# A decoder layer on eight cores: hidden scaling moved from GpSimd to VectorE, the up-weight half swap moved to the fp32 pass, and new instruction orders

## The chip, the cores and the metric

The kernel runs on the eight cores of one Trainium2 chip. Each core works on one batch element by itself; nothing is exchanged between cores. The time is in device microseconds, that of the slowest core of a run. Before the change it is 97.72 us, the median of three runs (97.26 to 98.32).

## The reference

One batch element is x, 512 tokens by 256 features, with a context of 512 rows by 256. Three blocks follow one another, each with a residual:

```
x = x + attention(layernorm(x))      # 16 heads of 16; scores squared, causal:
                                     #   o = (A @ v) / (sum(A) + 1e-5), A = (q k / 4)^2 masked; then @ Wo
x = x + mix(layernorm(x))            # h = x @ ctx^T; (gelu(h) * h) @ ctx
x = x + ffn(layernorm(x))            # h = quant_rows(x) @ quant_weights(w1); 3-tap depthwise convolution
                                     #   over tokens, + bias; silu; quant_rows(h) @ quant_weights(w2)

def act_quant(x):                    # by token
    scale = 127.0 / clip(max(abs(x), axis=-1), 1e-05);  return clip(round(x * scale), -128, 127) / scale
def weight_quant(w):                 # by whole matrix: -1, 0 or 1, times the mean of |w|
    scale = 1.0 / clip(mean(abs(w)), 1e-05);            return clip(round(w * scale), -1, 1) / scale
```

The feature width is 256 and the hidden width 1024. (The chunked scan of the attention with its squared feature map is the same sum as the masked squared scores.)

## The kernel before

Tokens lie in four tiles of 128 (t = 0 to 3), hidden features in eight blocks of 128, written as two halves of four blocks (h = 0, 1). The code is one block per engine; each engine's queue is a list of calls of small helper functions, written out by hand in one order, and each helper waits on semaphores by count. So an instruction that waits holds back everything behind it in its engine's list. PSUM has eight banks; the bank number is an argument of the calls, and TensorE's calls carry as extra arguments the semaphore counts that tell that the bank is free. Most of the program is fp32; the products of the feed-forward block are bf16.

**Opening.** SyncE issues all loads (from L266): x tile 0, the query and key weights in two halves, x tile 1, x tiles 2 and 3, w_v; then it waits for w_v (L275) and issues w_up (1 MB, into `act_out`, which serves as `w_raw`), w_o, the two forms of the context, the convolution's taps and bias, and w_down (1 MB). TensorE multiplies a matrix of ones (`keep_warm`, L1020) until the first norm is there. `heads_outside_dims` (L317 on GpSimd, L423 on ScalarE) reorders the query and key weights. 

**Attention.** For each tile: `norm1_transpose` (L1014), `project` to q and k and `values_of` (all L1009), `split_heads` (L692, VectorE), `scores` (L1060), `square` (L445, ScalarE, two halves per chunk), `mask` on the diagonal chunk (L330, GpSimd), `sum_values` (L1079), `oT_copy`, `o_rows` (L1088), `invert_denominator` and `divide`, `onT_transpose`, `wo_product`, `add_attention` (L759). There are ten chunks (t, j) of scores; a ring of five buffers holds their squares.

**Context mix.** `norm` (L676) and `norm2_transpose`, `context_up` (L1009), `gelu` (L473), `gate` (L765), `context_down` (L1126), `add_mix` (L770).

**Norms.** `stats` (L668) and `moments` (L672) on VectorE, `var_eps` (L296) and `rstd` (L301, a power) on GpSimd, `norm` on VectorE. The third norm is only centred (`centre3`); its row maximum is floored by `row_floor_square` (L307) and `row_floor` (L312) of GpSimd, and `row_clip`, `row_scale`, `round_rows` and `quantised_rows` make the bf16 rows.

**Weights.** For each of w_up (w = 0) and w_down (w = 1): `sum_weights` (L700 on VectorE for w_up, L478 on ScalarE for w_down), `weights_total` (L1049, one product with ones), `weight_mean`, `scale_weights` (L715 on VectorE, L485 on ScalarE), which multiplies and adds 12582912 so that fp32 rounds to an integer, `cap_weights` (L723), which caps at 1 and writes bf16, and `floor_up` (L732, L737) or `floor_down` (L743), which floors at -1. For the up weights the floor also swaps the two 64-column halves of every odd block, which `convolve` needs (`SWAPPED`): it does so in six instructions. Those that read the result wait until `quantise_up` has counted `UP_STEPS` = 8.

**Feed-forward.** `xqT_transpose` (L1139, L1140), `ffn_up` (L1009), `up_scaled` (L802, VectorE, undoes the scale), `convolve` (L1168) with tap diagonals that GpSimd builds (`tap_diagonals`, L342, eight of them), in windows w = 0 to 3 over the tokens, `silu` (L523). The last stage needs each token's largest hidden value. Tiles 0 and 1 get it by `block_max` (L809), `max_rows` (L1191), `token_max` (L814), `token_clip` (L826), `token_inverse` (L831); the inverse is spread over the partitions by `spread_hidden_scales` (L1196) and `s2B_copy` (L542); `scale_hidden` multiplies the half tile and `round_hidden` (L857) rounds it to bf16 in `hq`. Of its four half tiles, GpSimd scales the three of `POOL_SCALED` (L322) and VectorE (1, 1) (L847). Tiles 2 and 3 are instead transposed to rows (`hidden_rows`, L1178), reduced (`hidden_max`, L818), clipped (L824), quantised on ScalarE with `row_quant_factor` (L835, `row_quantise`, L530), transposed back (`rows_transposed_back`, L1185) and rounded by `rows_back`, on VectorE for the first half (L840) and on ScalarE for the second (L536). `ffn_down` (L1208) and `finish` (L863) end each tile, and SyncE stores it (L289).

## Time and profile before

| what | us |
|---|---|
| median of three runs | 97.72 |
| the profiled execution | 96.82 |
| its span, first to last instruction, slowest core | 95.1 |
| spans of the eight cores | 93.9 to 95.1 |
| VectorE busy | 58.5 |
| ScalarE busy | 58.0 |
| GpSimd busy | 34.2 |
| shares of the last chain: TensorE, DMA, VectorE | 65%, 14%, 13% |

The profile is of one execution, on its slowest core. Busy shares are means over stages with different limits, so each step of the change has to be read in its own stretch of the timeline. The chain that ended last is followed back from the last instruction: at each step to what released it, or to the instruction before it on its engine. In a timeline row an entry in square brackets is idle time of that engine ahead of the row, with what ended it; a row without brackets followed without idle time. Neighbouring instructions of one kind are merged in it, with their count.

### The profile page before, as it was taken

To read this page: it belongs to the slowest core of one execution; us is meant where nothing else is said; L and a number is where in the kernel's file an instruction comes from. 1 tells how busy PE (TensorE), PEld (TensorE's weight loads), DVE (VectorE), ACT (ScalarE), POOL (GpSimd) and SP (SyncE) were. 2 spreads that over 40 slices of the span, in tenths; PEclk is the share of its full clock that TensorE was granted. 3 is DMA by queue.
4 is the path that set the end of the run, shared out by engine and by line. 5 is a ranking of instruction groups with operands and counts; after the bars stand their busy time and mean duration, and the time that the engine had idled before them with its cause. 6 is when DMAs were issued, how large, how long until landed. Compare 5 with 4: busy or idle time off the path is not lost.

```text
span 95.1 us, 3090 instructions; the slowest of 8 cores (93.9 to 95.1 us)
## 1 busy us (share of the span) xinstructions
PE 88.4 (93%) x1280; PEld 74.0 (78%) x1280; DVE 58.5 (62%) x142; ACT 58.0 (61%) x115; POOL 34.2 (36%) x70
## 2 busy tenths in 40 slices
PE   4999999699999999999999999999999999975980
PEld 4998798579767696786968999789898888753860
DVE  1317440988992133475644138987799986999860
ACT  6025384938799498985965363045978576805940
POOL 6754644615996000920700300844060004910000
PEclk9999999999999999999999999999999999999998
DMA  2993198998000000000000000000000000000033
GB/s 57 143 235 116 38 336 166 343 289 275 9 0 7 3 0 7 0 7 0 3 0 7 0 0 0 7 0 0 0 7 7 0 7 0 7 0 0 0 110 110
DMA packets 4541, 5.46 MB, mean 57 GB/s; under 512 B 688, under 2 KB 3760, under 8 KB 4528
## 3 DMA queue, kind: packets, MB, share of 16 engines
q1 hardware_dynamic: 4528, 5.27, 20.2%
q8 instruction: 10, 0.16, 0.7%
q14 instruction: 3, 0.02, 0.1%
HBM read 4.75 MB, written 0.52 MB: 55 GB/s over the span
## 4 chain that ended last, share of the span: by engine, by line
PE 65%; DMA 14%; DVE 13%; SPq 2%; issue 1%; ACT 1%
PE psum L1009 20%; PE psum L1079 9%; PE psum L1060 9%; DMA act_out<-w_up 8%; PE psum L1126 8%; PE psum L1168 7%; DMA wv<-w_v 6%; PE psum L1014 3%; PE psum L1208 3%; DVE wsum L700 2%; PE psum L1088 2%; DVE hq L857 2%; PE psum L1185 2%; DVE am L809 2%; DVE mx L818 2%; DVE act_out L847 2%
## 5 line engine op out<-in xcount | busy, mean ns | idle before, releaser
L445 ACT ACTIVATE A<-psum 128x1024 f32<-128x1024 f32 x20 | 19.5, 1024 | 5.4 <-PE psum L1060 5.4
L330 POOL TENSOR_SCALAR_AFFINE_SELECT A<-A 128x1024 f32<-128x1024 f32 x8 | 8.6, 1092 | 11.2 <-ACT A L445 11.1
L1168 PE MATMUL psum<-hs,diags 64*64 64x128 f32 (+2 forms) x384 | 12.2, 273 | 0.0
L523 ACT ACTIVATE act_out<-psum,cb 128x128 f32<-128x128 f32 (+2 forms) x32 | 9.8, 370 | 3.3 <-PE psum L1168 3.2
L1060 PE MATMUL psum<-qT,kT 32*128 32x256 f32 x160 | 11.5, 400 | 0.0
L1168 PEld LDWEIGHTS psum<-hs,diags 64*64 64x64 f32 x384 | 10.4, 132 | 1.1 <-issue 0.3
L1079 PE MATMUL psum<-A,V 128*32 128x128 f32 x320 | 10.2, 275 | 0.0
L296 POOL TENSOR_SCALAR ve<-mv 128x1 f32<-128x1 f32 x12 | 3.2, 267 | 19.4 <-DVE mv L672 19.2
L1079 PEld LDWEIGHTS psum<-A,V 128*32 128x32 f32 x320 | 8.3, 110 | 1.8 <-issue 1.7
L1060 PEld LDWEIGHTS psum<-qT,kT 32*128 32x128 f32 x160 | 7.2, 184 | 2.5 <-issue 1.7
L1009 PE MATMUL psum<-xn2T,ctxT 128*128 128x128 f32 x64 | 8.2, 276 | 0.0
L1126 PE MATMUL psum<-ctxR,gT 128*128 128x256 f32 x32 | 8.2, 387 | 0.0
L1009 PE MATMUL psum<-xn1T,wqk 128*128 128x128 f32 x64 | 8.0, 278 | 0.1
L1009 PEld LDWEIGHTS psum<-xn1T,wqk 128*128 128x128 f32 x64 | 7.5, 192 | 0.5 <-ACT xn1T L427 0.3
L1009 PEld LDWEIGHTS psum<-xn2T,ctxT 128*128 128x128 f32 x64 | 7.7, 192 | 0.1
L1020 PE MATMUL psum<-ones 128*128 128x128 f32 x36 | 6.5, 359 | 1.2 <-POOL ones L350 1.2
L1020 PEld LDWEIGHTS psum<-ones 128*128 128x128 f32 x36 | 6.3, 271 | 1.2 <-POOL ones L350 1.2
L301 POOL TENSOR_TENSOR rs<-ve,neg_half 128x1 f32<-128x1 f32 x12 | 6.8, 566 | 0.8
L322 POOL TENSOR_TENSOR act_out<-act_out,s2B 128x512 f32<-128x512 f32 x3 | 3.9, 1334 | 8.4 <-ACT s2B L542 8.4
L1126 PEld LDWEIGHTS psum<-ctxR,gT 128*128 128x128 f32 x32 | 5.7, 190 | 1.1 <-issue 0.5
L802 DVE TENSOR_TENSOR hs<-psum,sB 128x512 f32<-128x512 f32 x8 | 5.4, 686 | 1.0 <-PE psum L1009 1.0
L1208 PE MATMUL psum<-w_dn_q,hq 128*128 128x256 bf16 x32 | 4.7, 273 | 0.8 <-DVE hq L857 0.7
(110 smaller groups left out, 155.5 us busy)
## 6 DMA issues: line engine op xcount, KB each, us to landing
act_out<-w_up SPq DMA_DIRECT2D x1, 1024.0 KB, 7.9
act_out<-w_down SPq DMA_DIRECT2D x1, 1024.0 KB, 8.5
wqk_raw<-w_qk SPq DMA_DIRECT2D x2, 256.0 KB, 4.4
ctxT<-ctx_cols SPq DMA_DIRECT2D x1, 512.0 KB, 9.6
ctxR<-ctx_rows SPq DMA_DIRECT2D x1, 512.0 KB, 11.3
out<-xn SPq DMA_DIRECT2D x4, 128.0 KB, 1.8
x_in<-x SPq DMA_DIRECT2D x2, 128.0 KB, 3.6
x_in<-x SPq DMA_DIRECT2D x1, 256.0 KB, 5.5
```

The costliest lines, as they stand in the source:

```text
L301: pool.tensor_tensor(rs[n][:, t:t + 1], ve[n][:, t:t + 1], neg_half[:, t:t + 1], ALU.pow).then_inc(rstd_ready[n], 1)
L330: pool.affine_select(out=own, in_=own, compare_op=ALU.is_ge, fill=0.0, base=0, pattern=[[0, 2 * KD * PAIR], [1, P]], channel_multiplier=-1 ...
L445: act.activation(A[:, c % RING, 2 * h:2 * h + 2, :, :, :].rearrange("p r m e n -> p (r m e n)"), psum[:, 2 * h:2 * h + 2, :].rearrange("p ...
L523: ins = act.activation(act_out[:, f, a:e], bank_view(bank, w, c, b)[:, n, :], ACT.Silu, bias=cb[:, f:f + 1])
L802: dve.tensor_tensor(hs[:, n * u:n * (u + 1), t * P + 1:(t + 1) * P + 1], psum[:, bank, :].rearrange("p (f t) -> p f t", f=n), sB[:, t, :]. ...
L1009: ins = pe.matmul(dst, lhsT, rhs, start=(n == 0), stop=(n == len(pairs) - 1))
L1020: pe.matmul(psum[:, bank, 0:P], operand[:, :], operand[:, :], start=True, stop=True)
L1060: ins = pe.matmul(psum[:, r, m * 2 * P:(m + 1) * 2 * P], kT[row:row + ROWS, j, m, :], qT[row:row + ROWS, t, m, :, :].rearrange("p e t -> p ...
L1079: ins = pe.matmul(psum[32 * a:32 * a + 32, bank, g * P:(g + 1) * P], V1[:, j, h, :], A[:, slot, r, m, e, :], start=(j == 0 and g == 0), st ...
L1126: ins = pe.matmul(psum[:, bank, 0:D], gT[:, t % 2, c, :], ctxR[:, c, :], start=(c == 0), stop=(c == NC - 1))
L1168: ins = pe.matmul(bank_view(bank, w, c, b)[col:col + Q, n, :], diags[row:row + Q, f, tap, :], hs[row:row + Q, f, a + tap:e + tap], start=( ...
L1208: ins = pe.matmul(psum[:, bank, 0:D], hq[:, f, t * P:(t + 1) * P], w_dn_q[:, f, :], start=(f == 0), stop=(f == NF - 1))
```

## The change

Five things are changed.

1. `POOL_SCALED` is empty. VectorE runs `scale_hidden` for all four half tiles of tiles 0 and 1, and GpSimd's queue ends with `rstd(2, 3)`.
2. The half swap of the odd up-weight blocks moves from `floor_up` to `cap_weights(0)`: three instructions (even blocks; the two halves of odd blocks) from fp32 to bf16, and one floor over all 2048 elements. `UP_STEPS` is 5.
3. SyncE waits for x tiles 2 and 3 and not for w_v before it issues w_up.
4. One more `keep_warm` product ahead of the first transposes and one more behind them; on ScalarE `heads_outside_dims(0, 1)` moves ahead of `xn1T_copy(0)`; the q projection of tile 0 comes before its k projection.
5. The orders of VectorE, ScalarE and TensorE and their banks are new, and four neighbours swap places on GpSimd.

The core of the diff (the order lists are cut to the parts of which the prediction speaks):

```diff
-    POOL_SCALED = ((0, 0), (0, 1), (1, 0))
-    UP_STEPS, DOWN_STEPS = 8, 3
+    POOL_SCALED = ()
+    UP_STEPS, DOWN_STEPS = 5, 3
...
-            sp.wait_ge(wv_loaded, 16)
+            sp.wait_ge(x_loaded[2], 16)
             sp.dma_start(w_raw[:, 0:KD * F].rearrange("p (k n) -> p k n", k=KD),
...
@@ GpSimd's list @@
+            row_floor_square(0)
             var_eps(2, 0)
+            row_floor(0)
             rstd(2, 0)
-            row_floor_square(0)
-            row_floor(0)
...
+            rstd(2, 2)
             row_floor(2)
-            rstd(2, 2)
...
             rstd(2, 3)
-            scale_hidden(0, 0)
-            scale_hidden(0, 1)
-            scale_hidden(1, 0)
...
@@ VectorE: the weight passes @@
+                if w == 0:
+                    src = w_raw[:, 0:KD * F].rearrange("p (g s h c) -> p g s h c", s=2, h=2, c=Q)
+                    dst = w_part.rearrange("p (g s h c) -> p g s h c", s=2, h=2, c=Q)
+                    pieces = [(dst[:, :, 0, :, :].rearrange("p g h c -> p g (h c)"),
+                               src[:, :, 0, :, :].rearrange("p g h c -> p g (h c)")),
+                              (dst[:, :, 1, 0, :], src[:, :, 1, 1, :]), (dst[:, :, 1, 1, :], src[:, :, 1, 0, :])]
+                else:
+                    pieces = [(w_dn_q[:, :, :].rearrange("p f n -> p (f n)"), w_raw[:, KD * F:2 * KD * F])]
+                quantise = (quantise_up, quantise_down)[w]
+                dve.wait_ge(quantise, 1)
+                for dst, src in pieces:
+                    dve.tensor_scalar(dst, src, MAGIC + 1.0, -MAGIC, ALU.min, ALU.add).then_inc(quantise, 1)
             def floor_up():
+                dve.wait_ge(quantise_up, 4)
+                dve.tensor_scalar(w_up_q[:, :, :].rearrange("p k n -> p (k n)"), w_part, -1.0, None,
+                                  ALU.max).then_inc(quantise_up, 1)
...
@@ VectorE's list, new, around the up weights @@
             sum_weights(0)
+            invert_denominator(0, 6)
+            divide(0, 6)
             split_heads(2, 5)
             weight_mean(0, 4)
             scale_weights(0)
             cap_weights(0)
+            add_attention(0, 7)
             floor_up()
             stats(1, 0)
+            split_heads(3, 6)
             moments(1, 0)
+            weight_mean(1, 5)
             norm(1, 0)
...
@@ VectorE's list, new, from the first block maximum on @@
             block_max(0)
             up_scaled(2, 0, 2)
             up_scaled(2, 1, 4)
             up_scaled(3, 0, 6)
             block_max(1)
+            up_scaled(3, 1, 1)
             token_max(0, 7)
             token_clip(0)
             token_inverse(0)
             block_max(2)
             token_max(1, 6)
+            scale_hidden(0, 0)
+            scale_hidden(0, 1)
             token_clip(1)
+            round_hidden(0, 0)
+            hidden_max(2, 0, 7)
+            round_hidden(0, 1)
             token_inverse(1)
+            hidden_max(2, 1, 4)
+            hidden_max(3, 0, 6)
+            token_clip(2)
+            hidden_max(3, 1, 2)
+            token_inverse(2)
+            token_clip(3)
+            row_quant_factor(2)
+            token_inverse(3)
+            scale_hidden(1, 0)
+            row_quant_factor(3)
+            round_hidden(1, 0)
             scale_hidden(1, 1)
             round_hidden(1, 1)
+            finish(0, 5)
+            rows_back(2, 0, 7)
+            finish(1, 0)
+            rows_back(3, 0, 6)
+            finish(2, 7)
+            finish(3, 6)
...
@@ ScalarE's list, new, the tail @@
+            token_undo(2)
+            token_undo(3)
+            row_quantise(2, 0, 7)
             row_quantise(2, 1, 4)
             row_quantise(3, 0, 6)
+            row_quantise(3, 1, 2)
             rows_back(2, 1, 4)
+            rows_back(3, 1, 5)
...
@@ TensorE's list, new, to the first transposes of the second norm @@
+            keep_warm(8, 3, ones)
             norm1_transpose(0, 4)
+            keep_warm(3, 3, ones)
+            project(0, 0, 4, (xn1T_ready, 1))
+            project(1, 0, 5)
+            norm1_transpose(1, 6)
+            values_of(0, 7)
             scores(0, 0)
+            project(1, 1, 7, (v_ready, 1))
+            project(0, 1, 6, (xn1T_ready, 2))
+            norm1_transpose(2, 5, (k_ready, 1))
+            values_of(1, 4, (q_ready, 1))
             scores(1, 1, (squared, 2))
+            values_of(2, 4, (v_ready, 2))
+            project(1, 2, 5, (xn1T_ready, 3))
+            sum_values(0, 0, 6, (q_ready, 2))
             scores(1, 0, (squared, 4))
+            o_rows(0, 6, (oT_ready, 1))
+            project(0, 2, 5, (k_ready, 3))
+            weights_total(0, 4, (v_ready, 3))
+            onT_transpose(0, 6, (o_normed, 1))
+            norm1_transpose(3, 7, (k_ready, 2))
             scores(2, 2, (squared, 6))
+            wo_product(0, 7, (xn1T_ready, 4))
+            project(0, 3, 6, (onT_ready, 1))
+            values_of(3, 4, (mean_ready[0], 1))
             scores(2, 0, (squared, 8))
+            sum_values(1, 0, 7, (x1_ready, 1))
             weights_total(1, 5, (q_ready, 3))
+            sum_values(1, 1, 7)
+            project(1, 3, 5, (mean_ready[1], 1))
+            norm2_transpose(0, 6, (q_ready, 4))
...
@@ TensorE's list, new, tile 3 of the mix @@
+            context_up(3, 0, 6, (xn2T_ready, 4))
             ffn_up(1, 0, 4, (xqT_ready, 2), (sB_ready, 2))
+            context_up(3, 1, 0, (hs_ready, 2))
+            context_down(3, 0, 6, (gated, 7))
+            ffn_up(1, 1, 4, (hs_ready, 3))
+            context_down(3, 1, 6)
+            xqT_transpose(2, 0, (gated, 8))
...
```

## Rows read from the trace of the kernel before

**Rows 1.** The page, busy us (share of the span) and instructions by engine.

```profile
PE 88.4 (93%) x1280; PEld 74.0 (78%) x1280; DVE 58.5 (62%) x142; ACT 58.0 (61%) x115; POOL 34.2 (36%) x70
```

**Rows 2.** Waits of TensorE: line, releaser, us in total, times, longest.

```profile
PE psum L1020 <- POOL ones L350: 1.2, 1, 1.2
```

**Rows 3.** Timeline of TensorE, opening: start us, us, line, operation, idle, releaser.

```profile
7.17 0.61 PE L1020 MATMUL psum<-ones 128*128 128x128 f32 x4
...
19.09 0.38 PE L1049 MATMUL psum<-wsum,ones 128*128 128x1 f32 x2 [0.78 <-DVE wsum L700]
...
23.34 1.15 PE L1060 MATMUL psum<-qT,kT 32*128 32x256 f32 x16
```

**Rows 4.** The chain that ended last, the up weights: start us, us.

```profile
8.81 7.91 DMA act_out<-w_up
```

**Rows 5.** Timeline of VectorE, first norms and the weight passes.

```profile
8.14 0.75 DVE L668 BATCH_NORM_STATS2 st<-x_in 128x6 f32<-128x256 f32 x2 [0.38 <-DMA x_in<-x]
...
19.93 1.29 DVE L715 TENSOR_SCALAR act_out<-act_out,wscale 128x2048 f32<-128x2048 f32 x1
...
22.95 1.54 DVE L723 TENSOR_SCALAR hq<-act_out 128x2048 bf16<-128x2048 f32 x1
...
25.44 1.92 DVE L737 TENSOR_SCALAR w_up_q<-hq 128x256 bf16<-128x256 bf16 x4
...
41.38 1.22 DVE L723 TENSOR_SCALAR w_dn_q<-act_out 128x2048 bf16<-128x2048 f32 x1
42.63 0.69 DVE L743 TENSOR_SCALAR w_dn_q<-w_dn_q 128x2048 bf16<-128x2048 bf16 x1
```

**Rows 6.** Timeline of GpSimd, 22 to 31 us.

```profile
22.43 0.51 POOL L342 TENSOR_TENSOR diags<-ident,cw 128x192 f32<-128x192 f32 x1 [2.94 <-DMA cb<-conv_b]
...
23.37 1.49 POOL L342 TENSOR_TENSOR diags<-ident,cw 128x192 f32<-128x192 f32 x1
...
27.23 2.13 POOL L330 TENSOR_SCALAR_AFFINE_SELECT A<-A 128x1024 f32<-128x1024 f32 x2
...
29.65 0.57 POOL L301 TENSOR_TENSOR rs<-ve,neg_half 128x1 f32<-128x1 f32 x1
```

**Rows 7.** Timeline of TensorE, 31 to 43 us.

```profile
31.68 0.44 PE L1014 MATMUL psum<-ident,xn 128*128 128x128 f32 x2
...
39.92 1.15 PE L1060 MATMUL psum<-qT,kT 32*128 32x256 f32 x16
41.00 1.96 PE L1079 MATMUL psum<-A,V 128*32 128x128 f32 x64
```

**Rows 8.** Timeline of VectorE, 68 us to the end.

```profile
68.41 0.42 DVE L770 TENSOR_TENSOR x<-psum,x 128x256 f32<-128x256 f32 x1 [0.59 <-PE psum L1126]
...
75.86 2.00 DVE L809 TENSOR_REDUCE am<-act_out 128x128 f32<-128x1024 f32 x1
...
81.03 1.48 DVE L857 TENSOR_SCALAR hq<-act_out 128x512 bf16<-128x512 f32 x1
82.43 1.76 DVE L847 TENSOR_TENSOR act_out<-act_out,s2B 128x512 f32<-128x512 f32 x1
...
84.71 0.41 DVE L857 TENSOR_SCALAR hq<-act_out 128x512 bf16<-128x512 f32 x1
...
86.88 0.14 DVE L835 TENSOR_SCALAR row_factor<-sc 128x1 f32<-128x1 f32 x1
...
92.47 0.48 DVE L863 SCALAR_TENSOR_TENSOR xn<-psum,sdq,x 128x256 f32<-128x256 f32 x1 [0.55 <-PE psum L1208]
```

**Rows 9.** Timeline of GpSimd, its last group.

```profile
79.73 3.92 POOL L322 TENSOR_TENSOR act_out<-act_out,s2B 128x512 f32<-128x512 f32 x3 [8.44 <-ACT s2B L542]
```

**Rows 10.** Timeline of ScalarE, the tail.

```profile
87.06 1.45 ACT L530 ACTIVATE act_out<-psum,magic,row_factor 128x512 f32<-128x512 f32 x2 [0.75 <-DVE row_factor L835]
...
91.00 0.69 ACT L536 ACTIVATE hq<-psum,minus_magic 128x512 bf16<-128x512 f32 x1 [0.38 <-PE psum L1185]
```

**Rows 11.** Groups by line and shape: count, busy us, mean ns, idle before.

```profile
L802 DVE TENSOR_TENSOR hs<-psum,sB 128x512 f32<-128x512 f32 x8 | 5.4, 686 | 1.0 <-PE psum L1009 1.0
```

More of the change, by code:

```diff
@@ L909, in _ @@
             centre3(0)
-            invert_denominator(2, 4)
             row_max(0)
-            divide(2, 4)
             row_clip(0)
+            row_scale(0)
             row_undo(0)
-            row_scale(0)
+            quantised_rows(0)
             gate(1, 0, 7)
-            quantised_rows(0)
-            add_attention(2, 4)
+            gate(1, 1, 6)
+            add_attention(2, 6)
             stats(1, 2)
@@ L957, in _ @@
             centre3(3)
-            up_scaled(1, 1, 0)
             row_max(3)
@@ L965, in _ @@
             block_max(0)
-            up_scaled(2, 0, 4)
-            up_scaled(2, 1, 5)
+            up_scaled(2, 0, 2)
+            up_scaled(2, 1, 4)
             up_scaled(3, 0, 6)
             block_max(1)
-            token_max(0, 1)
+            up_scaled(3, 1, 1)
+            token_max(0, 7)
             token_clip(0)
@@ L1251, in _ @@
-            onT_transpose(1, 6, (o_normed, 2))
+            sum_values(2, 0, 7, (oT_ready, 2))
+            o_rows(1, 5, (k_ready, 4))
+            context_up(0, 0, 6, (xn2T_ready, 1))
+            context_up(0, 1, 4, (v_ready, 4))
+            onT_transpose(1, 5, (o_normed, 2))
             scores(3, 3, (squared, 12))
-            wo_product(1, 4, (gated, 2))
-            sum_values(2, 0, 7, (v_ready, 4))
-            context_down(0, 0, 4, (x1_ready, 2))
+            sum_values(2, 1, 7)
+            wo_product(1, 5, (onT_ready, 2))
@@ L1256, in _ @@
+            sum_values(2, 2, 7)
             scores(3, 0, (squared, 14))
-            sum_values(2, 1, 7)
-            sum_values(2, 2, 7)
-            norm2_transpose(1, 6, (onT_ready, 2))
-            context_down(0, 1, 4)
+            context_down(0, 0, 6, (gated, 1))
+            o_rows(2, 4, (gated, 2))
+            context_down(0, 1, 6)
+            norm2_transpose(1, 7, (oT_ready, 3))
             scores(3, 1, (squared, 16))
-            o_rows(2, 4, (x2_ready, 1))
-            context_up(1, 0, 7, (oT_ready, 3))
@@ L1264, in _ @@
-            sum_values(3, 0, 6, (xn2T_ready, 2))
+            context_up(1, 0, 7, (xn2T_ready, 2))
+            context_up(1, 1, 6, (x2_ready, 1))
             onT_transpose(2, 4, (o_normed, 3))
+            sum_values(3, 0, 5, (x1_ready, 2))
             scores(3, 2, (squared, 18))
-            context_down(1, 0, 7, (gated, 3))
-            wo_product(2, 4, (onT_ready, 3))
-            sum_values(3, 1, 6)
-            sum_values(3, 2, 6)
-            sum_values(3, 3, 6)
-            norm2_transpose(2, 4, (x1_ready, 3))
@@ L1273, in _ @@
-            context_up(1, 1, 5, (gated, 1))
-            o_rows(3, 6, (oT_ready, 4))
-            xqT_transpose(0, 4, (xn2T_ready, 3))
-            context_up(2, 0, 0, (squared, 20))
-            ffn_up(0, 0, 5, (gated, 4))
-            onT_transpose(3, 6, (o_normed, 4))
-            context_down(1, 1, 7)
-            context_up(2, 1, 6, (onT_ready, 4))
-            wo_product(3, 7, (x2_ready, 2))
-            context_down(2, 0, 5, (hs_ready, 1))
-            context_down(2, 1, 5)
-            convolve(0, 0, (7, 6), (x1_ready, 4), (gated, 6))
@@ L1325, in _ @@
-            rows_transposed_back(3, 1, 6, (token_max_ready, 5), (rows_quantised, 3))
-            ffn_down(2, 1, 5)
-            ffn_down(3, 0, 7, (row_half_ready[0], 2))
-            ffn_down(3, 1, 7)
+            sum_values(3, 1, 5)
+            wo_product(2, 6, (gated, 4))
+            context_down(1, 0, 4, (onT_ready, 3))
+            sum_values(3, 2, 5)
+            sum_values(3, 3, 5)
+            context_down(1, 1, 4)
+            norm2_transpose(2, 6, (x1_ready, 3))
+            o_rows(3, 5, (oT_ready, 4))
@@ new lines, in _ @@
+            xqT_transpose(0, 7, (gated, 3))
+            context_up(2, 0, 6, (xn2T_ready, 3))
+            ffn_up(0, 0, 4, (x2_ready, 2))
+            onT_transpose(3, 5, (o_normed, 4))
+            context_up(2, 1, 7, (xqT_ready, 1), (sB_ready, 1))
+            wo_product(3, 5, (onT_ready, 4))
+            context_down(2, 0, 6, (gated, 5))
+            context_down(2, 1, 6)
+            convolve(0, 0, (5, 7), (x1_ready, 4), (gated, 6))
+            norm2_transpose(3, 6, (x2_ready, 3))
+            xqT_transpose(1, 4, (hs_ready, 1))
@@ L1332 @@
+            ffn_down(2, 0, 7, (row_half_ready[0], 1))
+            ffn_down(2, 1, 7)
+            ffn_down(3, 0, 6, (row_half_ready[0], 2))
+            ffn_down(3, 1, 6)
 def kernel(**inputs):
```

319 lines of the change are left out of this document (117 added, 202 removed).

## The prediction, made blind

> **What bounds the kernel now.** I read the busy totals first, then TensorE's waits and timeline, then the chain of waits, and last the other engines beside the stretches that the chain names. TensorE is busy for 88.4 of 95.1 us [rows 1], and the longest of the four idle entries among its waits is the 1.2 us at the very start, for the constants [rows 2]. From 19.09 us until window 2 of the convolution it has none. So for most of the span only TensorE's own work, or a stall new to its queue, can move the end. Two stretches are different. In the opening TensorE stands 0.78 us before the first `weights_total` [rows 3]; the chain says for what: the up weights are asked for at 8.81 us and land 7.91 us later, at 16.72 [rows 4], and the wait is released by their sum on VectorE [rows 3]. In the last 18 us the chain runs over VectorE: block maxima, two long instructions at 81.03 and 82.43, row maxima, the row factor [rows 8], then ScalarE's quantised rows and rows back [rows 10].
>
> **The opening.** One more `keep_warm` product ahead of the first transposes costs what two products of four passes show, 0.61 us [rows 3], halved: 0.3. The second added product, and ScalarE's head copy moved ahead of `xn1T_copy(0)` (its input is there before the transposes end), lie in the wait that follows: nothing; if that cover were gone, another 0.3. Loading: the wait for `wv` becomes one for the rest of x, which VectorE reads at 8.14 us [rows 5], while w_up was issued at 8.81 [rows 4]. All later loads start 0.66 us earlier. Sharing with the tail of `wv` can take that away, but nothing more, as `wv` is used behind the second transposes; bounds 0 to 0.66, I take 0.66. `weights_total(0)` is now placed behind `sum_values(0,0)`, `scores(1,0)`, `o_rows(0)` and a projection, near 22.0 us, 3 us or more behind its sum: the 0.78 us wait, and its restart, disappear. `scores(2,2)` began at 23.34 [rows 3]; ahead of it the new queue has the same amount of work (two projections fewer, two value products more). 23.34 - 0.8 + 0.3 gives 22.85. TensorE leads by 0.5 us.
>
> **The weight passes.** Removed from VectorE: six floors, 2.9 us (two from the cap's end at 24.49 to 25.44, then four in 1.92); added: one over 2048 elements, which the down weights show at 0.69. The cap in one instruction (1.54 us here, 1.22 for the down weights) becomes three over the same elements: I add 0.1 for each of two further starts [rows 5]. That frees 2.0 us of VectorE ahead of `add_attention(0)`, but VectorE wasn't late for anything there: the first norm's `rstd` on GpSimd ran at 29.65, behind eight diagonals and two masks [rows 6], and its transposes went at 31.68 with no idle entry on TensorE [rows 7]. The saving therefore counts nothing by itself.
> What it does to GpSimd counts. A diagonal takes 0.51 us, but the one beside VectorE's cap took 1.49, and four small floors beside the diagonals took 1.92, each as long as a diagonal [rows 5, 6]: long instructions of the two engines exclude each other. Before, scaling the up weights was over ahead of the first diagonal. Now it (1.29 us), the cap and one floor all fall into 23 to 28.5 us, on the eight diagonals (from 21.8, as the loads come earlier) and the masks. GpSimd needs 22.43 to 30.22 (29.65 + 0.57) now, that is 7.8 us with one cap (about 1.0) in it: 6.8 of its own. It gains 0.66 at the start and is stopped for the scaling 1.15, the cap 0.4 to 1.1 and the floor 0.5: between 2.0 and 2.8. So `rstd(1,0)` ends at 30.6 to 31.5, the norm 0.5 later. In the new queue `norm2_transpose(0)` comes up near 31.2, 0.5 us earlier than at 31.68. TensorE stalls 0 to 1.2 us; I take 0.3.
> The trace leaves the size open: the six floors changed nothing in the pace of the diagonals. The Trainium skill speaks for the upper end: its page SBUF — State Buffer, section "SBUF: two separate sides", calls the shared ports of VectorE and GpSimd an exclusive lock held for the full instruction, so every piece of the cap would stop GpSimd. By that rule the sum would lose 0.5 to 0.9 us more, which is the second case below.
>
> **The middle, 32 to 70 us.** Every product stays, in another order. I followed the new queues by the durations in the trace: scores take 1.08 from start to start, two summed chunks 1.9 [rows 7], and the other steps likewise, each by its own rows. The smallest margins are those before `context_down(3,0)` (0.3 us behind its gate), `ffn_up(0,0)` and `onT_transpose(3)` (0.4 each). Nothing waits, nothing is won: 0. If a cover were gone, each would cost its own lateness. Swapping the `rstd` and `row_floor` neighbours on GpSimd moves a reader by one 0.57 us power at most, inside these margins. At the end of the stretch `context_down(3,1)` stands behind `ffn_up(1,1)` instead of ahead of it: 0.45 later. With the lead of 0.5 and the stall of 0.3, `add_mix(3)` comes 0.25 later than 68.41. The three `up_scaled` then follow without the two waits for TensorE that separated them, 0.25 together, so the second block maximum ends where it does now, at 77.86 [rows 8].
>
> **The tail.** GpSimd's three scalings vanish: 3.92 us there [rows 9]. VectorE gets three more. The one it has took 1.76, but it began at 82.43 while GpSimd worked until 83.65: 0.55 of it lay after that. The 1.48 of `round_hidden(0,0)` likewise lay on GpSimd's second instruction; the same instruction with GpSimd idle takes 0.41 [rows 8, 9]. For a scaling with GpSimd idle no row exists. The nearest is `up_scaled`, also a product of 512 elements of fp32: 0.69, or 0.6 from start to start [rows 11]. I take 0.6; the bounds are 0.55 and 1.76. VectorE's sum over the tail: + 3 x 0.6, - 1.16 on the scaling it had, - 1.07 on the rounding: - 0.4.
> More comes from the order. Ahead of `row_quant_factor(2)` stood 1.48 + 1.76 + 0.41 of tiles 0 and 1; in the new order two scalings and two roundings (2.0) plus two row maxima of tile 3. Walked on from 77.86: `up_scaled(3,1)` 78.5, `token_max(1)` 80.3, the scalings until 81.7, `hidden_max(2,0)` from 82.2 (TensorE's transposes gate it), the others to 85.4, factor 85.8 against 86.88. ScalarE's four quantised quarters then run from 86.0 in 0.7 each without the gap between tile 2 and tile 3, and both `rows_back` of tile 3 (ScalarE's, VectorE's behind tile 1's scalings and `finish(1)`) end near 90.1, against 91.0 + 0.69 [rows 10]. What is late next is VectorE again, within 0.1 of ScalarE. Two half products and `finish(3)` follow: it ends at 91.8, against 92.47 + 0.48 [rows 8]. That is 1.15; the store stays.
>
> **Sum.** 0 up to 77.86 and - 1.15 behind it: - 1.2. The profiled execution took 96.82 us (a span of 95.1 and 1.7 around it), so it would be 95.6; it lies 0.9 under the median of the runs. Against that median I forecast 97.72 - 1.2 = 96.5 us.
>
> **Rivals.**
> (1) GpSimd loses the port for every weight pass: the stall before `norm2_transpose(0)` is 1.2 and not 0.3. Total - 0.3: 97.4. For it: 1.49 for a diagonal [rows 6]. Against it: the pace beside the floors.
> (2) Slower: a scaling costs VectorE its 1.76 even alone. All four lie in its queue before `rows_back(3,0)`, which sets the end, so each 0.1 more on one costs 0.4. 4 x 1.16 = 4.6 more, minus 1.2: 101.1. It turns to slower than before at 0.9 us for one. For it: that is the one duration the trace has [rows 8]. Against it: the end of GpSimd's third falls inside it [rows 9].
> (3) One queue of the new order meets a late producer in the middle (most likely gates of tile 3 or the squares behind `scale_weights(1)`), by 1.5 to 2.5 us: 98.0 to 99.0. The small margins speak for it, the 0.5 lead against it.
> (4) The order saves more: no stall at 31 us, and TensorE's lead of 0.5 lives to the second block maximum: - 1.9, 95.8.
>
> **Numbers.** My forecast has 0.42, (1) 0.25, (2) 0.05, (3) 0.16, (4) 0.12. About 1% is what this kernel's runs can tell from no change, so the bound of faster is 96.74. The forecast's own range, 95.9 to 97.1, lies on both sides of it. Faster: 0.28 of its 0.42, nearly all of (4), a little of (1): 0.43. Slower than 98.70: (2) and half of (3), with a little of the spread of the runs: 0.17. The rest, 0.40, is the same. For 8 in 10 the range goes from 95.4 to 98.4.
>
> **What would show it.** In the changed profile: no TensorE wait at the first `weights_total`; `scores(2,2)` near 22.9; at `norm2_transpose(0)` an idle entry released by VectorE's norm, 0.3 (1.2 in rival 1), and diagonals of more than 1 us beside the scaling and cap; scalings of 0.6 to 0.7 (1.7 in rival 2); roundings all 0.41; the second row maximum of tile 3 ahead of the first factor, and the factor some 8 us behind the second block maximum. Wrong would be a new TensorE wait over 0.5 us anywhere between 32 and 74 us, or a second block maximum later than 78.5.

## The result, and the profile after

The changed kernel takes 98.05 us (median of 20 runs), the kernel before 97.22 us in the 20 runs beside it (97.72 in the three shown ahead). The ratio is 1.0084, 95% interval 1.0063 to 1.0106. Forecast were 96.5 us and a gain; the time lies inside the range, but the kernel became slower. Executions in which one die took over 1% longer than the other at a lower granted clock, or which lay over 1.5% above the fastest of their kernel, are left out of the ratios and of the counts of cores below.

The prediction took 1% as the least that these runs can tell; the interval here is 0.2% to either side, so 0.8% slower is clear.

Each core's span and mean granted clock of TensorE come first (before: 93.9 to 95.1 us, no clock under 0.996). A core is said below to have lost the clock when this mean is under 0.99:

```profile
core 0: 94.5 us, clock 1.000
core 1: 94.9 us, clock 1.000
core 2: 94.1 us, clock 1.000
core 3: 94.8 us, clock 0.982
core 4: 96.3 us, clock 0.982
core 5: 94.0 us, clock 0.997
core 6: 95.0 us, clock 0.982
core 7: 95.5 us, clock 0.982
```

Four cores at 0.982, on both dies, and the slowest is one of them. The table of stretches of core 4 says where. A row has the stretch and its length, the busy us and the instructions of TensorE, its weight loads, VectorE, ScalarE and GpSimd, then the granted clock, where 1.00 is 2.4 GHz:

```profile
80.00:84.00 4.00, 4.00 (x85) 3.30 (x74) 2.96 (x9) 2.64 (x10) 0.00 (x0) 1.00 0.00 0
84.00:88.00 4.00, 1.88 (x18) 1.61 (x17) 4.00 (x13) 2.28 (x6) 0.00 (x0) 1.00 0.01 4
88.00:89.00 1.00, 1.00 (x9) 0.98 (x7) 0.96 (x4) 1.00 (x2) 0.00 (x0) 0.65 0.00 0
89.00:91.00 2.00, 2.00 (x11) 1.73 (x10) 1.04 (x2) 0.95 (x2) 0.00 (x0) 0.50 0.19 66
```

From 89 to 91 us TensorE is at 0.50 of full speed, its 1.2 GHz level, and starts 11 products where core 2 starts 21. Ahead of that it stood idle. TensorE's timeline on core 4:

```profile
84.68 0.60 PE L1170 MATMUL psum<-ident,act_out 128*128 128x128 f32 x4
87.40 0.63 PE L1177 MATMUL psum<-ident,act_out 128*128 128x128 f32 x4 [2.12 <-ACT act_out L520]
87.86 0.63 PE L1200 MATMUL psum<-w_dn_q,hq 128*128 128x256 bf16 x4
88.30 1.05 PE L1177 MATMUL psum<-ident,act_out 128*128 128x128 f32 x4
89.14 1.06 PE L1200 MATMUL psum<-w_dn_q,hq 128*128 128x256 bf16 x4
90.00 1.88 PE L1177 MATMUL psum<-ident,act_out 128*128 128x128 f32 x8
91.70 1.92 PE L1200 MATMUL psum<-w_dn_q,hq 128*128 128x256 bf16 x16
```

and on core 2, which had the same wait and kept the 2.4 GHz level:

```profile
86.89 0.62 PE L1177 MATMUL psum<-ident,act_out 128*128 128x128 f32 x4 [2.12 <-ACT act_out L520]
87.35 0.60 PE L1200 MATMUL psum<-w_dn_q,hq 128*128 128x256 bf16 x4
87.78 0.60 PE L1177 MATMUL psum<-ident,act_out 128*128 128x128 f32 x4
88.22 0.60 PE L1200 MATMUL psum<-w_dn_q,hq 128*128 128x256 bf16 x4
88.66 1.04 PE L1177 MATMUL psum<-ident,act_out 128*128 128x128 f32 x8
89.53 1.91 PE L1200 MATMUL psum<-w_dn_q,hq 128*128 128x256 bf16 x16
```

The same four products take 0.60 or 1.05 us. The kernel before had two shorter waits there (core 1), 0.71 us before `ffn_down(0,1)` and 1.01 before `rows_transposed_back(2,0)`:

```profile
85.18 0.61 PE L1208 MATMUL psum<-w_dn_q,hq 128*128 128x256 bf16 x4 [0.71 <-DVE hq L857]
85.63 0.60 PE L1178 MATMUL psum<-ident,act_out 128*128 128x128 f32 x4
86.37 0.61 PE L1208 MATMUL psum<-w_dn_q,hq 128*128 128x256 bf16 x4
87.99 0.63 PE L1185 MATMUL psum<-ident,act_out 128*128 128x128 f32 x4 [1.01 <-ACT act_out L530]
```

Between them stood `ffn_down(0,1)`, the last `hidden_rows` and `ffn_down(1,0)`; the new order has one wait, of 2.12. The tail of a core that loses the clock is 1.67 us longer. In the comparison's 17 executions 76 of 136 cores lost the clock so, 3 to 6 in each, and the slowest core was one of them every time.

The rest is small terms of both signs. Means over the eight cores of one profiled execution of each kernel, in us. Here and in the experiments the end is that of `finish(3)` on VectorE, and "behind the block maximum" is counted from the end of the second one:

| stretch | before | after | difference |
|---|---|---|---|
| start to the first projection | 7.94 | 8.23 | +0.29 |
| to the convolution's second group of products | 60.47 | 60.72 | +0.25 |
| to the end of the second block maximum | 8.88 | 9.06 | +0.18 |
| to the end, clock kept | 15.10 | 13.87 | -1.23 |
| to the end, clock lost | none | 15.54 | +0.44 |

With the clock kept the sum is -0.5; losing it adds 1.67 to a core, and the slowest core of every execution had lost it.

Inside the second stretch, cores without any stall take 60.02 before and 60.42 after: 0.40 more of TensorE's own work. Of this, 0.18 stands ahead of `norm2_transpose(0)` (22.74 us from the first projection before, 22.92 after, on such cores) and 0.22 behind it. Stalls make up the rest: 0.45 in the mean before, 0.30 after. The 0.78 us wait of [rows 3] stood on two of eight cores only (0.8 and 0.5; two others waited 0.7 for `add_attention`). The tail on VectorE, core 4, is to be read beside [rows 8]:

```profile
81.07 1.29 DVE L836 TENSOR_TENSOR act_out<-act_out,s2B 128x512 f32<-128x512 f32 x2
...
82.34 0.42 DVE L846 TENSOR_SCALAR hq<-act_out 128x512 bf16<-128x512 f32 x1
...
86.17 0.14 DVE L824 TENSOR_SCALAR row_factor<-sc 128x1 f32<-128x1 f32 x1
...
86.37 0.67 DVE L836 TENSOR_TENSOR act_out<-act_out,s2B 128x512 f32<-128x512 f32 x1
```

Two scalings take 1.29 together, one alone 0.67 (1.76 before, beside GpSimd), a rounding 0.42. The factor comes 7.6 us behind the block maximum, not 9.0.

### The profile page after: what moved, and what is told of

Same layout as the page of the kernel before. It is cut to its first block, busy times and chain, and to the rows that moved or that the text cites. A ratio compares the mean times of both kernels' runs of the same rounds, so it can differ in the third digit from the quotient of the medians.

```text
span 96.3 us, 3095 instructions; the slowest of 8 cores (94.0 to 96.3 us)
## 1 busy us (share of the span) xinstructions
PE 89.5 (93%) x1284; PEld 76.5 (79%) x1284; DVE 58.7 (61%) x142; ACT 57.7 (60%) x115; POOL 30.4 (32%) x67
## 4 chain that ended last, share of the span: by engine, by line
PE 81%; DVE 13%; ACT 1%; issue 1%; POOL 0%; POOLq 0%
PE psum L1001 24%; PE psum L1071 10%; PE psum L1052 9%; PE psum L1160 9%; PE psum L1118 8%; PE psum L1012 7%; DVE hq L722 3%; PE psum L1177 3%; PE psum L1200 3%; DVE mx L807 3%; PE psum L1006 2%; PE psum L1080 2%; DVE am L798 2%; DVE act_out L705 2%; DVE hs L791 1%
## 5 line engine op out<-in xcount | busy, mean ns | idle before, releaser
L1160 PE MATMUL psum<-hs,diags 64*64 64x128 f32 (+2 forms) x384 | 11.7, 271 | 0.0
L1012 PE MATMUL psum<-ones 128*128 128x128 f32 x40 | 7.4, 364 | 1.2 <-POOL ones L343 1.2
L1012 PEld LDWEIGHTS psum<-ones 128*128 128x128 f32 x40 | 7.1, 277 | 1.2 <-POOL ones L343 1.2
L736 DVE RECIPROCAL rden<-psum 128x16 f32<-128x16 f32 x4 | 1.0, 253 | 8.3 <-PE psum L1080 8.3
L446 ACT ACTIVATE oT<-psum,eps_den 128x512 f32<-128x512 f32 x4 | 2.7, 687 | 4.7 <-PE psum L1071 4.7
```

Source lines behind the costliest of these rows:

```text
L1012: pe.matmul(psum[:, bank, 0:P], operand[:, :], operand[:, :], start=True, stop=True)
L1160: ins = pe.matmul(bank_view(bank, w, c, b)[col:col + Q, n, :], diags[row:row + Q, f, tap, :], hs[row:row + Q, f, a + tap:e + tap], start=( ...
```

## Experiments on the clock

**Filling the wait.** The changed kernel with

```diff
             hidden_rows(3, 1, 2, (silu_ready, 18))
+            keep_warm(8, 3, ones)
             rows_transposed_back(2, 0, 7, (token_max_ready, 3), (rows_quantised, 1))
```

> The changed kernel with eight keep_warm products on a free bank in TensorE's queue behind hidden_rows(3,1), which fill most of its 2.12 us wait ahead of the first transposes back. Theory A (the wait lets TensorE's granted clock fall to its lower level, and that is what makes the slowest core slow): all cores stay at 1.00 to the end, their spans lie near the 94.5 us that the cores without the fall have now, the slowest near 95.3, and the time is about 96.6 us, 1.3 to 1.6 under the changed kernel and 0.6 under the kernel before. Rival B (the loss lies in the opening, the weight passes and the middle alone, the low clock being chance): no difference from the changed kernel, 98.0.

Measured: 96.56 us against 97.31, ratio 0.9939 (0.9912 to 0.9967); no core of 96 below 0.99; 13.87 us behind the block maximum on all eight cores. Eight products whose result nobody reads (x16 in the row, two passes each) fill the wait but for 0.33 us, core 1:

```profile
84.45 1.95 PE L1012 MATMUL psum<-ones 128*128 128x128 f32 x16
86.74 0.63 PE L1177 MATMUL psum<-ident,act_out 128*128 128x128 f32 x4 [0.33 <-ACT act_out L520]
```

They turn 0.8% slower into 0.6% faster. Forecast were 1.2 us less and found 0.8 more, a miss of 2.0; the two ratios are 1.4 us apart, so 1.4 of the 2.0 is the clock's. The other 0.6 is mostly in the table's second stretch: +0.25, where -0.8 at `weights_total` and +0.3 at `norm2_transpose(0)` had been forecast.

**How long a wait does it.** The same with three products, and with one.

> e1_fill with three keep_warm products in TensorE's wait of the tail instead of eight, so about 0.65 us of the 2.1 is filled and 1.4 to 1.5 us are left idle. Theory A (the clock falls behind the length of a single wait): with 1.5 us left it falls on fewer cores or none; if on none, the time is that of e1_fill, 96.5 to 96.7, with all clocks above 0.995; if on one core of eight or more in most executions, 97.5 to 98, with some at 0.98. Rival (any wait on TensorE there that isn't filled costs the clock in proportion): clocks of 0.985 to 0.99 on most cores and 97.3.

> e1_fill with one keep_warm product in TensorE's wait of the tail, not eight: about 1.9 us are left idle. The clock fell on 76 of 136 cores at 2.1 us and on 1 of 32 at 1.4 us. Theory (it depends on how long the single wait is, with a narrow transition): on some of 32 cores, between 3 and 15, at 0.982 for the span, and time 97.5 to 98. Rival (it is any wait above 1.5 us that does it): on half of the cores, 98.0 as the changed kernel.

Measured: with three, 1.4 us are idle and 1 of 32 cores lost the clock; with one, 1.9 us are idle and 0 of 80 did (96.91 us, ratio 0.9960, 0.9932 to 0.9988), against 76 of 136 at 2.1 us. The wait with one product, core 0:

```profile
87.81 0.63 PE L1177 MATMUL psum<-ident,act_out 128*128 128x128 f32 x4 [1.89 <-ACT act_out L520]
```

Both expectations for one product (3 to 15 cores, or half) were wrong: 0.2 us less waiting is already enough here. With three, 97.42 us (four runs, ratio 1.0019, 0.9962 to 1.0075) was above the 96.5 to 96.7 of a kept clock. Its profiled execution has the stall of the section on the weight passes, 1.2 to 1.4 us on three of its cores; that this makes up the whole difference is not shown.

**The same wait in the kernel before.** Its two half products behind the first transposes back instead of ahead of them, which makes one wait of 3.1 us; and the same with twelve `keep_warm` products in it.

```diff
-            ffn_down(0, 1, 7)
             hidden_rows(3, 1, 1, (silu_ready, 20))
-            ffn_down(1, 0, 2, (silu_ready, 20))
+            keep_warm(12, 3, ones)              # in the second of the two only
             rows_transposed_back(2, 0, 5, (token_max_ready, 3), (rows_quantised, 1))
+            ffn_down(0, 1, 7)
+            ffn_down(1, 0, 2, (silu_ready, 20))
```

> The kernel before, in which ffn_down(0,1) and ffn_down(1,0) are moved behind the first transposes back, so that its two waits in the tail (0.7 and 1.0 us) become one of about 3 us. Theory A: most cores fall to the lower clock behind it (mean near 0.98) and the time rises by 1.5 to 2, to about 98.9, of which some 0.4 is the two half products that now stand behind the wait. Rival B: the clock stays, and only those 0.4 are lost: 97.6.

> The same as e2_gap_before with twelve keep_warm products in the wait. Theory A: the clock stays at 1.00 and the time is 97.6, over 1 us under e2_gap_before. Rival B: the same time as e2_gap_before.

Measured: 100.09 us, ratio 1.0297 (1.0255 to 1.0338), 43 of 48 cores below 0.99; filled 97.98, ratio 1.0057 (1.0022 to 1.0092), none. So the clock costs 2.4%, and the order with the two half products later 0.6%. Unfilled, the kernel rose by 2.8 us where 1.5 to 2 had been expected; some cores kept the low clock for twice as long (means of 0.965, not 0.982). On five of eight cores the first four products behind the wait already ran at half rate, on core 5 so:

```profile
87.74 1.08 PE L1185 MATMUL psum<-ident,act_out 128*128 128x128 f32 x4 [3.08 <-ACT act_out L530]
88.61 2.77 PE L1208 MATMUL psum<-w_dn_q,hq 128*128 128x256 bf16 x12
```

So neither VectorE's scaling nor the other new orders are needed for the loss; a merged wait alone brings it. The Trainium skill (TensorE: Matmul & The Clock Gate, Part 1) says that the clock follows how busy the engine has lately been; these runs agree, with a clock of 0.50 on most cores behind waits of 2.1 and 3.1 us and of 1.00 where products stood in them.

## Experiments on the tail

**The changed tail alone**, put on the kernel before (GpSimd scales nothing; VectorE's, ScalarE's and TensorE's orders behind `token_max(1)` as after; `up_scaled(3,1)` where it was), without and with eight `keep_warm` products:

> The same as e5_tail_filled without the keep_warm products. Theory: TensorE waits about 2 us ahead of the first transposes back, three to five cores fall to the lower clock, and the time is that of the kernel before plus 0 to 0.7 us, a ratio of 1.000 to 1.007. Rival (the clock fell in the changed kernel for a reason ahead of the tail): as fast as e5_tail_filled.

> The kernel before up to the convolution of window 3, with the changed kernel's tail alone: all four scalings on VectorE, its orders on VectorE, ScalarE and TensorE from token_max(1) on (banks adapted), and eight keep_warm products behind hidden_rows(3,1). Theory: the tail order and the scalings give back 1.1 to 1.2 us of the 15.1 between the second block maximum and the end, the clock stays at 1.00, and nothing of the 0.7 us lost ahead of it appears: about 1.1 us under the kernel before, a ratio of 0.988. Rival (the tail gains only because the stretch ahead of it had been delayed, so that its inputs were ready): less than 0.5 us under the kernel before.

Measured: 98.44, ratio 1.0139 (1.0092 to 1.0187), 21 of 32 cores below 0.99; filled 96.94, ratio 0.9962 (0.9928 to 0.9995), none. The clock again, with nothing changed ahead of the tail, and twice the loss expected (a ratio of 1.007 at most). But the filled tail gains only 0.3 us, not 1.1: 14.81 behind the block maximum against 15.10. The rest of the 1.23 is not to be had from the orders behind `token_max(1)` alone. Two further steps:

```diff
             ffn_up(3, 0, 6, (silu_ready, 6))
+            ffn_up(3, 1, 3, (xqT_ready, 4), (sB_ready, 4))
...
-            ffn_up(3, 1, 7, (silu_ready, 10))
...
             block_max(1)
+            up_scaled(3, 1, 3)
...
-            up_scaled(3, 1, 7)
...
-            token_undo(3)                       # the second kernel only
             row_quantise(2, 0, 5)
             row_quantise(2, 1, 4)
+            token_undo(3)
```

> The kernel before with the changed tail, its wait filled by keep_warm products (e5_tail_filled), and with ffn_up(3,1) directly behind ffn_up(3,0), up_scaled(3,1) directly behind block_max(1), as the changed kernel has them. Theory: the tail's gain of 1.2 us needs the last up_scaled early, since its old place held TensorE back by two waits of 0.4 and 0.55; then the end comes 13.9 us behind the second block maximum (14.8 in e5_tail_filled, 15.1 before), and the time is about 96.0 to 96.1, ratio 0.988. Rival: the tail's gain came from elsewhere (the cores' order of the whole middle); the end stays 14.6 to 14.8 behind the block maximum, 96.8 to 96.9, ratio 0.996.

> e13_up_ahead with ScalarE's token_undo(3) (0.29 us, between row factor 2 and the first quantised row of tile 2) behind row_quantise(2,1). Theory: ScalarE's four quantised quarters set the end of the tail, so 0.2 to 0.3 us come off: 13.6 to 13.7 from second block maximum to end, 95.8. Rival: VectorE's scalings, roundings and finishes set it as well, or finish(3) waits for what token_undo(3) gives; then the same as e13_up_ahead within 0.1, or later by 0.2.

Measured: 14.51 and 14.41 behind the block maximum, ratios 0.9955 (0.9911 to 0.9999) and 0.9946 (0.9902 to 0.9991). In the traces that is 0.3 for the earlier `up_scaled`, not 0.9, and 0.1 for `token_undo`; the times are too close together to tell these apart. Where most of the last 0.5 seems to lie is seen on VectorE (core 1 of the kernel with `ffn_up(3,1)` ahead):

```profile
81.38 0.41 DVE L854 TENSOR_SCALAR hq<-act_out 128x512 bf16<-128x512 f32 x1
82.67 0.69 DVE L815 TENSOR_REDUCE mx<-psum 128x1 f32<-128x512 f32 x1 [0.88 <-PE psum L1178]
```

It waits for the first transposes of tile 2 (0.17 in the changed kernel). TensorE starts these 4.35 us behind the block maximum there, 4.65 in the kernel before, and 3.64 in the changed one. About 0.3 of the 0.7 is that TensorE is further with the convolution of the changed kernel when the block maximum ends; the other 0.4 comes later, in the products and short waits up to the transposes. This is read off the timelines; no run moves these transposes alone.

**GpSimd scales again**, in the filled changed kernel, three half tiles as before (one execution; the row is of core 2):

> e1_fill with the first part of the change undone inside the new order: GpSimd scales (0,0), (0,1) and (1,0), at the end of its queue, and VectorE only (1,1). Theory (the two engines exclude each other and GpSimd takes 1.3 us for one): the first two run until 2.6 us behind s2B of tile 0, VectorE's roundings and the row maxima behind them come later, and the stretch from the second block maximum to the end grows from 13.87 us to about 15. Rival (the gain of the tail is in the order, not in the engine): at most 14.1.

```profile
82.19 1.47 DVE L856 TENSOR_SCALAR hq<-act_out 128x512 bf16<-128x512 f32 x1 [1.08 <-POOL act_out L322]
```

Measured: 98.23 us, 15.01 behind the block maximum, 1.14 more than with VectorE's scalings; the rounding waits 1.08 us for GpSimd and then takes 1.47. In the new order moving the scaling is worth 1.14 of the 1.23; the new order with GpSimd's scaling ends only 0.1 earlier than the kernel before. What the scaling alone gives in the old order no run shows: the 0.3 above has the tail's new order in it.

## Experiments on the weight passes and the opening

**The passes of before** in the changed kernel (cap in one, six floors):

> The changed kernel with the weight passes of the kernel before: one cap instruction and six floors that swap the halves, UP_STEPS 8, still in the new order. If the three cap instructions beside GpSimd's masks are what makes VectorE late (2.2 to 3.3 us for them now), x1 of tile 0 comes 0.6 to 1.8 us earlier, but six floors of 0.5 each beside GpSimd stand ahead of the first norm. Theory: TensorE's 0.4 to 0.6 us stand before sum_values(1,0) goes away on the cores that have it, and one of up to 1 us comes back before norm2_transpose(0): the time is within 0.4 us of the changed kernel. Rival (the swapped cap costs the 0.7 us that the second block maximum is late): 0.5 to 0.7 us faster.

Measured: ratio 1.0083 (1.0035 to 1.0131), as the changed kernel's, but from only four of 13 executions; the median of all 13 is 98.70 us. So the rival, 0.5 to 0.7 us faster, falls, and whether the old passes are as good or some tenths worse stays open. The profiled execution has the rest of the theory: no core waits for x1 before `sum_values(1,0)`, and up to 1.2 us stand later instead, for `weight_mean(1)` on three cores and for the norm on a fourth. The second block maximum ends at 78.33 us in the mean of its cores, at 78.01 in the changed kernel: the swapped cap is not what makes it late.

**The cap later**, in the filled changed kernel:

```diff
-            cap_weights(0)
             add_attention(0, 7)
-            floor_up()
             stats(1, 0)
             split_heads(3, 6)
             moments(1, 0)
+            cap_weights(0)
             weight_mean(1, 5)
             norm(1, 0)
+            floor_up()
```

> The changed kernel with eight keep_warm products behind hidden_rows(3,1) (e1_fill), and with VectorE's queue around the norm of tile 1's first half in the order of before: add_attention(0) and the statistics ahead of cap_weights(0), floor_up behind norm(1,0). Theory: the cap in three pieces, standing ahead of add_attention(0), is what made x1 and the norm late for TensorE (idle entries of 0.2 to 0.7 us before sum_values(1,0) or norm2_transpose(0) on four cores, 0.3 in the mean). Then these go and the stretch from the first projection to the second convolve group takes about 60.4 us on every core instead of 60.7 in the mean; time 96.2 to 96.3, against 96.56. Rival: the cap, standing later, is then late for the next floor or for sum_values of the up weights, and a wait of the same size stands elsewhere: 96.5 to 96.7.

Measured: 96.64, ratio 0.9921 (0.9886 to 0.9956), the rival's 96.5 to 96.7. The wait for x1 was gone, but `norm2_transpose(0)` still waited, 0.2 on three cores and 0.9 on one. In four executions with the cap early (the changed kernel, and it with eight, three and one product in the tail; 32 cores) the stall up to `norm2_transpose(0)` ranged over 0 to 1.6 us, and on 30 cores it followed one thing: how long after the first projection GpSimd began its diagonals. At 11.6 to 12.0 us the stall was 0.3 to 0.6; at 12.9 to 13.4 none; at 13.8 to 13.9, 0.4 to 0.5; at 14.3, 0.8; at 14.4 to 14.6, 1.0 to 1.1; at 14.9 to 15.2, 1.4 to 1.6. (The other two lost 0.8 us at one group of scores, with no releaser that the trace shows.) GpSimd's timelines, core 2 of the kernel with three products in the tail,

```profile
23.35 1.44 POOL L335 TENSOR_TENSOR diags<-ident,cw 128x192 f32<-128x192 f32 x1 [3.46 <-DMA cb<-conv_b]
24.76 0.95 POOL L335 TENSOR_TENSOR diags<-ident,cw_swapped 128x192 f32<-128x192 f32 x1
...
29.30 2.13 POOL L323 TENSOR_SCALAR_AFFINE_SELECT A<-A 128x1024 f32<-128x1024 f32 x2
...
31.71 0.57 POOL L301 TENSOR_TENSOR rs<-ve,neg_half 128x1 f32<-128x1 f32 x1
```

say it: the diagonals wait for `conv_b`, 4 KB, issued behind 2.3 MB of other loads and landed 9.3 us after its issue. Then they run beside VectorE's scaling and cap, push the masks out, and the norm's `rstd` starts at 31.71. [Rows 6] had the same releaser at 22.43.

**These loads earlier**, in the filled changed kernel and in the one with the later cap:

```diff
             sp.dma_start(wv[:, :, :], w_v.rearrange("(k p) n -> p k n", p=P)).then_inc(wv_loaded, 16)
+            sp.dma_start(cw[:, :, :], conv_w).then_inc(conv_loaded, 16)
+            sp.dma_start(cw_swapped[0:Q, :, :], conv_w[Q:P]).then_inc(conv_loaded, 16)
+            sp.dma_start(cw_swapped[Q:P, :, :], conv_w[0:Q]).then_inc(conv_loaded, 16)
+            sp.dma_start(cb[:, :], conv_b).then_inc(conv_loaded, 16)
             sp.wait_ge(x_loaded[2], 16)
             # w_up, w_o, both contexts; the four loads stood behind these
```

> e1_fill with the four loads for the convolution (cw, cw_swapped twice, cb) asked for ahead of the up weights, in the 4.5 us in which the DMA queue's engine waits for x, instead of behind the contexts. Theory: conv_b's landing sets when GpSimd starts its diagonals, and this sets the stall before norm2_transpose(0). Then the diagonals start 11.6 us behind the first projection on all eight cores, its masks and not its diagonals lie beside VectorE's cap, x1 is late by 0.5 on each core, and from the first projection to norm2_transpose(0) it is 23.4 on every core (22.9 to 24.5 in the runs so far). Time 96.6, as e1_fill. Rival: the start of the diagonals and the stall have another common cause; then it goes on varying from core to core.

> The same early loads in e10_cap_later, whose cap stands behind add_attention(0) and the first norm's statistics. Theory: diagonals at 11.6 us on every core and no piece of the cap ahead of x1, so no stall is left: 22.9 us from the first projection to norm2_transpose(0) on all cores (22.9 to 24.2 in e10_cap_later, where it followed the diagonals), and the slowest core is better by some 0.4: 96.2 to 96.3. Rival: without the late load something else is late on one core or another, 96.6 as before.

Measured: 96.65, ratio 0.9927 (0.9899 to 0.9956), the time with the late loads as expected, with 23.4 us from projection to `norm2_transpose(0)` on six cores, 23.2 and 23.6 on two; the diagonals start 11.6 us behind the projection on all but one, which was held up itself (11.8). Core 0:

```profile
19.78 0.51 POOL L335 TENSOR_TENSOR diags<-ident,cw 128x192 f32<-128x192 f32 x1
...
25.13 2.40 POOL L323 TENSOR_SCALAR_AFFINE_SELECT A<-A 128x1024 f32<-128x1024 f32 x2 [1.59 <-ACT A L435]
```

With the later cap too: 96.24, ratio 0.9893 (0.9850 to 0.9936), 22.9 us on six cores and 23.2 on two. The load is the cause of the scatter, and the cap beside the masks that of the remaining 0.5: in the first kernel, core 0, the three pieces take

```profile
24.66 3.15 DVE L722 TENSOR_SCALAR hq<-act_out 128x1024 bf16<-128x1024 f32 x3
27.73 0.41 DVE L748 TENSOR_TENSOR x<-psum,x_in 128x256 f32<-128x256 f32 x1
```

and x1 is late; beside diagonals the same pieces take 2.17, and behind the statistics, as here, 1.83 (core 3 of the second kernel). The Trainium skill's DMA: Bandwidth & Descriptors (Queues, rings and completion order) says that descriptors of one ring are consumed in its order; `conv_b` landing 3.8 us after its issue here, not 9.3, agrees.

**The opening as before**, 7 and 2 `keep_warm` products, on top of that:

> e16_conv_early_cap_later with the keep_warm products of the opening as in the kernel before, 7 and 2 instead of 8 and 3. Theory: the one ahead of the first transposes costs its 0.3 us in full, as the prediction had it: 95.9 to 96.0, with the first transposes 0.3 earlier in the mean. Rival: the loads or the copies of the head weights are waited for instead (wait behind xn1T or wqk of 0.2 to 0.8 us as seen on one core of e13_up_ahead): 96.2, the same.

Measured: 95.97 us, ratio 0.9863 (0.9824 to 0.9902), 0.27 below the kernel with 8 and 3, though two cores now wait 0.3 to 0.5 for `xn1T`. The intervals of the two overlap, and in the profiled executions the first transposes come only 0.05 earlier in the mean, not 0.3. All 18 profiled executions together show the term: the first transposes start at 7.01 us in the mean with 7 and 2 products (eight executions), at 7.28 with 8 and 3 (ten). This is the fastest: 1.4% under the kernel before, where the change as made is 0.8% over it.

## An experiment on the middle

`sum_values(2,1)` next to `(2,2)` and `(3,1)` next to `(3,2)` in TensorE's queue, to test whether the 0.40 us of added work are changes from one kind of product to another (one execution):

> e1_fill (the changed kernel with the wait filled) with two chunks of summed values moved next to others, as the kernel before had them: sum_values(2,1) directly before (2,2), and (3,1) before (3,2) and (3,3). In the traces a chunk alone takes 1.01 us from start to start and a second one directly behind it 0.88. Theory (each switch of TensorE between kinds of product costs about 0.1 us): from the first projection to the second convolution call 60.42 us, where nothing waits, becomes 60.15 to 60.2. Rival (the 0.4 us by which this stretch is longer than the shortest of the kernel before are hidden waits): unchanged or longer.

```profile
37.54 1.96 PE L1071 MATMUL psum<-A,V 128*32 128x128 f32 x64
...
47.78 1.08 PE L1071 MATMUL psum<-A,V 128*32 128x128 f32 x32
...
51.79 2.83 PE L1071 MATMUL psum<-A,V 128*32 128x128 f32 x96
```

The rows are of core 4. Measured: 60.50 us on a core without the earlier stalls, not 60.15 to 60.2. From `scores(3,2)` on it was 0.14 less; ahead of that 0.22 more, since `context_down(0,0)` now waited 0.3 for its gate. Two chunks together take 1.89 us from start to start, two apart 2 x 1.01, so each split costs 0.13; that a split costs something is shown, but not that all of the 0.40 is this.

## Why the prediction was wrong, by its steps

- **Opening.** +0.3 forecast, +0.29 found in these two executions, +0.27 over all 18.
- **First `weights_total`.** The wait went, as said, but -0.8 was mis-sized: it was read off the slowest core of one execution. This wait stood on two of eight cores, and all stalls of that stretch together come to 0.45 in the mean. The loads did start 0.6 us earlier in the mean (w_up at 7.5 to 8.2 us instead of 8.1 to 8.9); from issue to landing w_up took 4.8 to 7.6 us after and 4.9 to 7.9 before.
- **Weight passes.** 0.3 forecast, 0.30 in the mean, and the second place named (`norm2_transpose(0)`) was one of two; the other is x1 before `sum_values(1,0)`. Rival 1's 1.2 us occurs (up to 1.6), on a few cores. What decides was in [rows 6] and was not followed: the release of the diagonals by `conv_b`. The Trainium skill's exclusive lock (SBUF — State Buffer, section "SBUF: two separate sides") agrees with the pieces of the cap on core 4, 877 to 1307 ns beside masks, but did not make every core lose 0.5 to 0.9 more: where the diagonals began at 12.9 to 13.4 us behind the projection, there was no stall.
- **Middle.** Forecast 0. No product was late by 0.5 us or more there, so rival 3 did not come; but TensorE's own work grew by 0.22 behind `norm2_transpose(0)`, and by 0.18 ahead of it, where the prediction had counted the work as the same. Durations were walked through for lateness, and the added splits of `sum_values` were not priced. Moving `context_down(3,1)` costs 0.45 and was forecast so; from `add_mix(3)` to the block maximum 0.27 comes back, forecast 0.25. Together +0.18. Of the prediction's signs of being wrong, no wait over 0.5 us stood between 32 and 74 us, but the second block maximum ended at 78.60 on the slowest core, past the 78.5 named.
- **Tail.** -1.15 forecast, -1.23 found where the clock stays, +0.44 where it is lost. Scalings 0.6 forecast, 0.67 found; rival 2 is out. Though right in size, this is the step that failed: it ends with "Two half products and `finish(3)` follow: it ends at 91.8", and prices TensorE's last work by rows at 2.4 GHz. The walk followed VectorE and ScalarE and never asked what TensorE did meanwhile. Moving `ffn_down(1,0)` behind `rows_transposed_back(2,0)` with the rounding of tile 0 early joined the waits of 0.7 and 1.0, and the joint wait of 2.1 took the clock on over half of the cores, 1.67 us on each. None of the four rivals had it, nor did "what would show it" name the granted clock.

## What to carry to other kernels

Where an order is changed, list the waits of TensorE that it joins as well as those it removes, and look at the granted clock of every core behind the longest; a handful of unread products in such a wait is the cheap test, and was the remedy here. Read a wait on all cores before pricing its removal. When an idle entry names a DMA of a few KB, look at what was issued ahead of it: four lines moved up took a scatter of up to 1.6 us out of this kernel.

## What was not expected of the hardware

- A single idle stretch of 2.1 us behind busy TensorE halved its clock on 76 of 136 cores, for some 3 us; 1.9 us did so on 0 of 80 and 1.4 us on 1 of 32. Cores with the same wait in one execution differ.
- The first transposes begin anywhere from 6.5 to 7.7 us before and 6.7 to 8.0 after, on cores doing the same work. TensorE gets through 6 or 7 instructions of `keep_warm` in a microsecond at first and 12 later, and the pace changes between 4 and 5 us on core 3 of the changed kernel, between 7 and 8 on core 0. The granted clock reads 1.00 all the while, so that this is the clock is a guess. The scatter of 1.2 to 1.4 us between cores is larger than most terms of the sum.
- What remains open: which part of the 0.40 us of TensorE's own work is splits, and why core by core the clock falls or stays at 2.1 us.
